# One running total for two spans in the segment-sum walk of a two-layer graph network

## The chip, the cores and the metric

One core of a Trainium2 chip runs the whole program in one launch. The metric is device time in microseconds (us): the median of three executions. A "span" in the profile's header is the time from the first to the last instruction of one profiled execution; in the walk described below a "span" is a piece of work. The text says "the execution" where the first could be meant.

## The reference

12500 nodes with 128 features (float32), 200000 edges sorted by destination. Two graph layers with a residual and a layer norm behind each.

```python
# layer 0, on x [12500, 128]
h = relu(x @ W_ft + b_ft); pos = h[:, :3]
dpos = pos[src] - pos[dst]; dist = norm(dpos); dist_norm = dist / max(dist)
dir_sum = sum(dpos / (dist + 1e-8))
transformed = h[src] @ W_conv + b_conv
for i in range(4):                       # four views
    v_rel = velocity_factor * min(dist_norm, v_obs[i])
    aberr = 1 / (1/sqrt(1 - v_rel**2) * (1 + v_rel * dir_sum))
    agg = segment_sum(transformed * aberr, dst, 12500)
    views.append(relu(batch_norm(agg)) * softmax(attention[i]))
z = relu(layer_norm(concat(views) @ W1 + b1)) @ W2 + b2
x = layer_norm(x + z)
# layer 1: degree-weighted segment_sum by src of relu(x @ W.T + b)[dst]
out = layer_norm(x + layer1(x))
```

The change lies in the line `agg = segment_sum(...)`, for all four views at once.

## The kernel before

The program is a row of stages with a barrier of all engines between them. The first stage (0 to 95 us) computes rows per node and, on VectorE in small pieces between its quads of tiles, some lists that the walk needs: `find_firsts` (L658), `find_steps` (L670 to L676), `keep_steps` (L680 to L683), and later the tests that decide whether the edges are sorted. A first walk over the edges (to some 1590 us) gathers the rows `transformed[src]` of most edges into `gathered` in DRAM and computes the distances. A short stage then computes `aberr` and loads ahead. The **second walk** (1622 to 2344 us) forms the segment sums, and the stage behind it reads them from `aggT` for the batch norm.

The second walk takes the edges in order of destination. A unit is 5 tiles of 128 edges (`TPU = 5`), a span is 2 units; there are 314 units (`NU`) and 157 spans (`NG`). A unit's destinations lie within 56 consecutive nodes (`WIN`), a span's within 112 (`SPAN`). Per unit:

- VectorE writes `put` (L1753), the 0/1 matrix of which edge falls on which of the 56 nodes, and `weighed` (L1761), `put` times the weights of three views; ScalarE does the fourth view in five activations (L1799);
- PE sums: `pw[56 nodes x 4 views] += row_in(tile).T @ weighed(tile)` over 5 tiles (L1832, two passes each), once the unit's weights are there; four banks `pw` go round;
- VectorE adds `pw` into the running total at the unit's offset (`add`, L1743), one unit pair late: the add for unit u-2 stands behind the weighing of unit u.

Per span, ScalarE starts a new running total with `shift` (L1811): it copies the last total, moved left by as many columns as the span's first node is ahead of the last span's, into the next of four rooms `total[h]` (`TOTALS = 4`, each `VIEWS` x 2 x 112 columns, the right half always zero). It waits until both units of the span before are added and until the store of the span four back has landed, which frees the room. SP stores the first 112 columns of a span's total to `aggT` (L1711). Spans overlap in nodes, so a later store overwrites columns of an earlier one with the more complete sum; therefore each store waits (`gate`, L103) until the store before it has landed. SP's queue holds, in this order for each span g: the wait for PE to have summed span g-8, the load of the rows of span g (L1521, into a ring of 8 buffers `row_in`), and the store of span g-4 (`STORE_LAG`).

The last 3 or 4 of a span's 10 tiles (`LATES = (3, 4)` by turns) are not loaded but gathered from `node_table` by GpSimd (L1528), one indirect DMA a tile, in a queue of its own: it waits for ScalarE's copy of the indices (L1535, staged 6 spans ahead of the span that ScalarE weighs) and for PE to be done with span g-8. The first 8 spans are loaded and gathered in the stage ahead of the walk. ScalarE's queue for a span is: indices (L1535), scales of the span two ahead (L1787, L1788), five activations for each unit, then `shift`.

Of the kernel before, what the change touches and what calls it, by code (L numbers as in the profile page):

```python
# [3 lines left out]

P = 128
F = 128
VIEWS = 4
ROW = 132
TPU = 5
WIN = 56  # L10
SPAN = 112
# [21 lines left out]
I32 = mybir.dt.int32  # L33
ALU = mybir.AluOpType
# [84 lines left out]
def resnorm_gnn(nc, x, src, dst, edge_weight, W_ft, b_ft, W_conv, b_conv, velocity_factor,  # L119
# [6 lines left out]
    UE = TPU * P  # L126
    NU = 2 * -(-E // (2 * UE))
    NG = NU // 2
    FU = E // UE
    TAIL = (E - FU * UE) // TPU  # L130
    assert TAIL * TPU == E - FU * UE and TAIL % 32 == 0 and NU - FU <= 2
# [41 lines left out]
    with top:  # L173
        def tensor(ctx, name, shape, dt=FP32):
            return ctx.enter_context(nc.sbuf_tensor(name, shape, dt))
# [59 lines left out]
        span_base = tensor(top, "span_base", [1, NG], I32)  # L235
        span_step = tensor(top, "span_step", [1, NG], I32)
# [82 lines left out]
        with ExitStack() as ctx:  # L319
# [23 lines left out]
            node_i = tensor(ctx, "node_i", [P, BLOCKS], I32)  # L343
            over = tensor(ctx, "over", [P, 5])
            steps = tensor(ctx, "steps", [1, NG])
            worst = tensor(ctx, "worst", [P, 1])
            worst_all = tensor(ctx, "worst_all", [1, 1])
            win_first_f = tensor(ctx, "win_first_f", [1, BLOCKED])
# [272 lines left out]
            def _(dve):  # L621
# [46 lines left out]
                def find_steps():  # L668
# [7 lines left out]
                    chain.link(nc.vector.tensor_tensor(steps[:, 1:NG], first2[:, 1:NG], first2[:, 0:NG - 1],  # L676
                                                       ALU.subtract))

                def keep_steps():
                    nc.vector.tensor_scalar(span_step[:, :], steps[:, :], 0.0, float(SPAN), ALU.max, ALU.min)  # L680
                    nc.vector.tensor_copy(unit_base[:, :], first[:, :])
                    nc.vector.tensor_copy(span_base[:, :], first2[:, :])
                    nc.vector.tensor_copy(unit_off[:, :], offset[:, :])  # L683

                def small_constants():
                    dve.wait_ge(constants, 2)
# [73 lines left out]
                def body(q):  # L760
                    add_bias(q)
                    if q.c == 1:
                        small_constants()
                    if q.c == FIRST_ROUND - 2:
                        cast_rows(0)
                    if q.c == FIRST_ROUND - 1:
                        cast_rows(1)
                    if q.c == dst_at:
                        find_firsts()
                    if q.c == dst_at + 1:  # L770
                        find_steps()
                    if q.c == dst_at + 2:
# [901 lines left out]
        with nc.If(is_sorted()):  # L1674

            with ExitStack() as ctx:
                ALL = RING
                AHEAD = 2
                STORE_LAG = 4
                put = [tensor(ctx, f"w_put{b}", [P, TPU, WIN]) for b in range(4)]  # L1680
                weighed = [tensor(ctx, f"w_weighed{b}", [P, TPU, VIEWS, WIN]) for b in range(4)]
                total = [tensor(ctx, f"w_total{h}", [P, VIEWS, 2 * SPAN]) for h in range(TOTALS)]
                pw = [bank(ctx, f"w_pw{b}", [P, VIEWS, WIN]) for b in range(4)]
                scales = [bank(ctx, f"w_scales{s}", [P, VIEWS + 1, 2 * TPU]) for s in range(TOTALS)]
                scales_held = sem(ctx, "w_scales_held")
# [9 lines left out]
                RR = -(-NG // ALL)  # L1695
                RLAST = NG - ALL * (RR - 1)

                def units(i, spans):

                    for s in range(spans):  # L1700
                        for a in range(2):
                            yield ALL * i + s, s, 2 * (ALL * i + s) + a, 2 * s + a

                @block.sync
                def _(sp):
                    def store(g, h):
# [17 lines left out]
                    for g in range(NG - STORE_LAG, NG):  # L1724
                        store(g, g % TOTALS)
                    sp.wait_ge(stored, 16 * NG)

                @block.vector
                def _(dve):
                    for h in range(TOTALS):  # L1730
                        nc.vector.memset(total[h][:, :, :], 0.0).then_inc(totals_cleared, 1)
                    dve.wait_ge(totals_cleared, TOTALS)

                    def add(g, h, a, b):

                        off = dve.value_load(unit_off[0:1, bass.ds(2 * g + a, 1)], min_val=0,
                                             max_val=SPAN - WIN)
# [5 lines left out]
                        nc.vector.tensor_tensor(total[h][:, :, bass.ds(off, WIN)],  # L1743
                                                total[h][:, :, bass.ds(off, WIN)], pw[b][:, :, :], ALU.add)\
                            .then_inc(unit_added, 1)

                    def weigh(i, spans):
                        for g, s, u, b in units(i, spans):
# [17 lines left out]
                            last.then_inc(by_vector, 1)  # L1766

                            if not (isinstance(g, int) and g == 0):
                                add(g - 1, (s - 1) % TOTALS, b % 2, (b - 2) % 4)

                    rounds(dve, RR, weigh, RLAST, ALL)
                    for a in range(2):
                        add(NG - 1, (NG - 1) % TOTALS, a, (2 * (NG - 1) + a) % 4)

                @block.scalar
                def _(act):
# [29 lines left out]
                    def shift(g, h):  # L1806

                        step = act.value_load(span_step[0:1, bass.ds(g, 1)], min_val=0, max_val=SPAN)
# [7 lines left out]
                    act.wait_ge(totals_cleared, TOTALS)  # L1816
                    rounds(act, RR - 1, weigh, ALL, ALL)
                    weigh(RR - 1, RLAST)

# [1530 lines left out]
```

## Time and profile before

| | us |
|---|---|
| median of 3 runs | 4047.23 (4041.81 to 4056.73) |
| the profiled execution | 4053.78 |
| its span, first to last instruction | 4052.2 |
| its mean granted TensorE clock | 0.930 |

| engine | busy us | share |
|---|---|---|
| PE (TensorE matmul) | 3308.9 | 82% |
| DVE (VectorE) | 3124.5 | 77% |
| ACT (ScalarE) | 2832.1 | 70% |
| POOL (GpSimd) | 2715.2 | 67% |

How to read it: the shares are means over stages with different limits, so no stage's bound can be taken from them. In a row of a group, "x157 | 89.0, 567 | 185.6 <-DMA ..." means 157 instructions, 89.0 us busy in all, 567 ns one, and 185.6 us for which the engine stood idle just ahead of them, with what ended most of it. SPq rows are DMA issues of SP's queue.

### The profile page before, as it was taken

To read this page: it belongs to the slowest core of one execution; us is meant where nothing else is said; L and a number is where in the kernel's file an instruction comes from. 1 tells how busy PE (TensorE), PEld (TensorE's weight loads), DVE (VectorE), ACT (ScalarE), POOL (GpSimd) and SP (SyncE) were. 2 spreads that over 40 slices of the span, in tenths; PEclk is the share of its full clock that TensorE was granted. 3 is DMA by queue.
4 is the path that set the end of the run, shared out by engine and by line. 5 is a ranking of instruction groups with operands and counts; after the bars stand their busy time and mean duration, and the time that the engine had idled before them with its cause. 6 is when DMAs were issued, how large, how long until landed. Compare 5 with 4: busy or idle time off the path is not lost. (4 is left out here: it accounts for less than half of the span.)

```text
span 4052.2 us, 112775 instructions
## 1 busy us (share of the span) xinstructions
PE 3308.9 (82%) x30227; PEld 3058.4 (75%) x30227; DVE 3124.5 (77%) x9490; ACT 2832.1 (70%) x6989; POOL 2715.2 (67%) x2871
## 2 busy tenths in 40 slices
PE   7777777777888880888888808984999999999998
PEld 5666666666777670888888807874999999999998
DVE  4888888888888888877777776874777777777776
ACT  4777778777778771777777604445777787878776
POOL 1677777777777773677777500776777777777775
PEclk9889999999888885999999959997999999999999
DMA  6444444444444442687878785874333333333332
GB/s 165 135 117 117 120 120 118 118 121 122 119 118 124 119 121 59 156 203 199 201 199 203 184 260 170 249 234 113 76 75 74 74 74 74 74 74 74 74 74 55
DMA packets 607943, 522.77 MB, mean 129 GB/s; under 512 B 336465, under 2 KB 501665, under 8 KB 607833
## 3 DMA queue, kind: packets, MB, share of 16 engines
q1 hardware_dynamic: 471000, 296.84, 26.6%
q0 software_dynamic: 91248, 188.95, 20.3%
q10 hardware_dynamic: 45585, 35.71, 2.8%
q8 instruction: 46, 0.75, 0.1%
q14 instruction: 64, 0.52, 0.0%
HBM read 343.60 MB, written 177.59 MB: 129 GB/s over the span
## 5 line engine op out<-in xcount | busy, mean ns | idle before, releaser
L998 POOL DMA_INDIRECT w_src_row<-node_table,w_at_src x1021 | 967.7, 948 | 329.8 <-issue 293.7
L2704 POOL DMA_INDIRECT edge_room<-h_table,g_at_dst x980 | 938.0, 957 | 319.1 <-issue 268.5
L1832 PE MATMUL w_pw<-w_weighed,w_row_in 128*128 128x224 f32 x3140 | 625.7, 356 | 129.5 <-ACT w_weighed L1799 127.5
L1832 PEld LDWEIGHTS w_pw<-w_weighed,w_row_in 128*128 128x128 f32 x3140 | 585.4, 190 | 169.8 <-issue 163.9
L1528 POOL DMA_INDIRECT w_row_in<-node_table,w_at_late x549 | 526.7, 959 | 248.6 <-issue 148.6
L2843 PE MATMUL g_ps<-edge_room,g_same 128*128 128x129 f32 x3920 | 481.4, 278 | 0.0
L2843 PEld LDWEIGHTS g_ps<-edge_room,g_same 128*128 128x128 f32 x3920 | 454.2, 192 | 0.0
L2939 DVE TENSOR_TENSOR g_pick<-g_sp,node_f 128x1024 bf16<-128x1024 f32 x196 | 239.4, 1222 | 261.8 <-PE g_sp L2807 242.6
L2927 DVE TENSOR_SCALAR g_same<-iota_f,g_lo,g_record 128x256 f32<-128x256 f32 x1176 | 408.5, 414 | 8.9 <-DVE g_lo L2917 8.8
L2855 PE MATMUL g_ps<-edge_room,g_win_same 128*128 128x129 f32 x3136 | 392.8, 278 | 1.8 <-ACT edge_room L2756 1.8
L1170 PE MATMUL w_rec<-w_vals,w_hot_wide 128*128 128x112 f32 x3140 | 386.8, 278 | 0.0
L1799 ACT ACTIVATE w_weighed<-w_put,aberr_room 128x56 f32<-128x56 f32 x1570 | 382.7, 327 | 5.1 <-DVE w_put L1753 3.7
L1054 ACT ACTIVATE w_apart<-w_pr,w_neg_p 56x512 bf16<-56x512 f32 (+1 forms) x471 | 288.0, 611 | 134.8 <-PE w_pr L1131 112.8
L2269 POOL DMA_INDIRECT early_room<-h_low,pre_at x196 | 187.9, 958 | 276.4 <-DMA h_low<-h 216.9
L2855 PEld LDWEIGHTS g_ps<-edge_room,g_win_same 128*128 128x128 f32 x3136 | 365.6, 191 | 2.0 <-issue 2.0
L1170 PEld LDWEIGHTS w_rec<-w_vals,w_hot_wide 128*128 128x128 f32 x3140 | 362.7, 192 | 0.0
L2721 ACT ACTIVATE src_lo<-iota_f,g_neg_lo 128x256 bf16<-128x256 f32 x784 | 334.1, 500 | 28.8 <-issue 28.8
L2730 ACT ACTIVATE g_win_same<-src_hi,g_win_record 128x256 f32<-128x256 bf16 x784 | 334.1, 496 | 9.9
L2821 PE MATMUL g_pw<-g_held_part,g_pick 128*128 128x128 bf16 x4704 | 296.3, 220 | 43.8 <-DVE g_pick L2939 29.7
L1761 DVE TENSOR_TENSOR w_weighed<-w_put,w_scales 128x840 f32<-128x840 f32 x314 | 322.9, 1028 | 10.8
L2821 PEld LDWEIGHTS g_pw<-g_held_part,g_pick 128*128 128x128 bf16 x4704 | 276.5, 98 | 54.8 <-DVE g_pick L2939 38.6
L1058 ACT ACTIVATE w_pick<-w_apart,w_one_c 56x512 bf16<-56x512 bf16 (+1 forms) x471 | 306.3, 650 | 15.4
(325 smaller groups left out, 6367.2 us busy)
## 6 DMA issues: line engine op xcount, KB each, us to landing
gathered<-w_src_row SPq DMA_DIRECT2D x79, 462.0 KB
w_row_in<-gathered SPq DMA_DIRECT2D x79, 462.0 KB
aggT<-w_total SPq DMA_DIRECT2D x157, 224.0 KB
gathered<-w_src_row SPq DMA_DIRECT2D x78, 396.0 KB
w_row_in<-gathered SPq DMA_DIRECT2D x78, 396.0 KB
aggT<-w_zeros ACTq DMA_DIRECT2D x157, 159.5 KB
a_in<-aggT SPq DMA_DIRECT2D x50, 500.0 KB
a_again<-aggT SPq DMA_DIRECT2D x24, 1024.0 KB
```

The costliest lines, as they stand in the source:

```text
L998: pool.indirect_dma_start(src_row[q.h][:, k, :], None, node_table, bass.IndirectOffsetOnAxis(ap=at_src[q.h][:, k:k + 1], axis=0),).then_in ...
L1170: last = nc.tensor.matmul(rec[:, :, :], hot_wide[q.h][:, t, :], vals[q.h][:, :, t, :], start=(opens and t == 0), stop=(closes(q) and t == ...
L1528: pool.indirect_dma_start(row_in[s][:, 2 * TPU - m + a, :], None, node_table, bass.IndirectOffsetOnAxis(ap=at_late[s][:, a:a + 1], axis=0) ...
L1799: last = nc.scalar.activation(weighed[b % 4][:, k, v, :], put[b % 4][:, k, :], ACT.Copy, scale=aberr[:, v, bass.ds(u * TPU + k, 1)])
L1832: last = nc.tensor.matmul(pw[b % 4][:, :, :], row_in[s][:, b % 2 * TPU + k, 0:F], weighed[b % 4][:, k, :, :], start=(k == 0), stop=(k == T ...
L2704: pool.indirect_dma_start(h_row[r][:, j, 0:F], None, h1_table, bass.IndirectOffsetOnAxis(ap=at_dst[r][:, j:j + 1], axis=0),).then_inc(rows ...
L2721: last = nc.scalar.activation(apart[:, j, :], iota_f[:, :], ACT.Abs, bias=neg_lo[q.h][:, r * PW + j:r * PW + j + 1])
L2730: last = nc.scalar.activation(win_same[e][:, j, :], equal[:, j, :], ACT.Copy, scale=win_record[q.h][:, r * PW + j, 1:2])
L2821: last = nc.tensor.matmul(pw[e][:, j, :], pick[e][:, j, i, :], held_part[k][:, r * PW + j, i, :], start=(i == 0 and k == 0), stop=(i == BL ...
L2843: last = nc.tensor.matmul(ps[q.h][t][:, :], same[r][:, j, t * P:(t + 1) * P], rows_of(q, r, j), start=(r == 0 and j == 0), stop=False, ski ...
L2855: last = nc.tensor.matmul(ps[q.h][t][:, :], win_same[e][:, j, t * P:(t + 1) * P], win_row[e][:, j, :], start=False, stop=(r == PARTS - 1 a ...
L2927: last = nc.vector.tensor_scalar(same[r][:, j, :], iota_f[:, :], lo[r][:, j:j + 1], record[r][:, j, 1:2], ALU.is_equal, ALU.mult)
```

## The change

Two spans, 4 units, make a pair: 79 pairs, the last of one span. They share one running total of 224 columns. `shift` and `store` run once a pair, over 224 columns; the rooms for totals are two in place of four, each twice as wide. SP stores pair n when it has loaded span 2n+5, in the second span of a pair. The lists of the first stage are formed for pairs: `find_pairs` is added behind `find_steps`, and `keep_steps` keeps its results.

```diff
@@ find_pairs, new, called behind find_steps
+                def find_pairs():
+                    nc.vector.tensor_scalar(
+                        pair_first[:, 0:FP],
+                        first2[:, 0:2 * FP].rearrange("p (g a) -> p g a", a=2)[:, :, 0],
+                        float(N - 2 * SPAN), None, ALU.min)
+                    nc.vector.memset(pair_steps[:, 0:1], 0.0)
+                    if NP > FP:
+                        nc.vector.tensor_scalar(pair_first[:, FP:NP], first2[:, NG - 1:NG],
+                                                float(N - 2 * SPAN), None, ALU.min)
+                    chain.link(nc.vector.memset(pair_off[:, :], 0.0))
+                    nc.vector.tensor_tensor(
+                        pair_off[:, 0:4 * FP].rearrange("p (g a) -> p g a", a=4),
+                        first[:, 0:4 * FP].rearrange("p (g a) -> p g a", a=4),
+                        pair_first[:, 0:FP].unsqueeze(2).to_broadcast([1, FP, 4]), ALU.subtract)
+                    if NP > FP:
+                        nc.vector.tensor_tensor(
+                            pair_off[:, 4 * FP:NU], first[:, 4 * FP:NU],
+                            pair_first[:, FP:NP].to_broadcast([1, NU - 4 * FP]), ALU.subtract)
+                    chain.link(nc.vector.tensor_tensor(
+                        pair_steps[:, 1:NP], pair_first[:, 1:NP], pair_first[:, 0:NP - 1], ALU.subtract))
...
@@ the second walk
-                STORE_LAG = 4
+                PAIR_LAG = 2
+                SUMS = 2
...
-                total = [tensor(ctx, f"w_total{h}", [P, VIEWS, 2 * SPAN]) for h in range(TOTALS)]
+                total = [tensor(ctx, f"w_total{h}", [P, VIEWS, 4 * SPAN]) for h in range(SUMS)]
...
+                def pair(i, s):
+
+                    n = ALL // 2 * i + s // 2
+                    units = 4 * (n + 1)
+                    return Pair(n, s // 2 % SUMS, min(units, NU) if isinstance(units, int) else units)
...
@@ SP
-                        base = sp.value_load(span_base[0:1, bass.ds(g, 1)], min_val=0, max_val=N - SPAN)
-                        gate(sp, unit_added, 2 * (g + 1), store_passed)
-                        gate(sp, stored, 16 * g, store_passed)
-                        sp.dma_start(aggT[:, :, bass.ds(base, SPAN)], total[h][:, :, 0:SPAN])\
+                        base = sp.value_load(pair_base[0:1, bass.ds(p.n, 1)], min_val=0,
+                                             max_val=N - 2 * SPAN)
+                        gate(sp, unit_added, p.units, store_passed)
+                        gate(sp, stored, 16 * p.n, store_passed)
+                        sp.dma_start(aggT[:, :, bass.ds(base, 2 * SPAN)], total[p.h][:, :, 0:2 * SPAN])\
...
-                            if not (isinstance(g, int) and g < STORE_LAG):
-                                store(g - STORE_LAG, (s - STORE_LAG) % TOTALS)
+                            if s % 2 == 1:
+                                p = pair(i, s - 2 * PAIR_LAG)
+                                if not (isinstance(p.n, int) and p.n < 0):
+                                    store(p)
...
@@ VectorE, add
-                        if a == 0:
-                            dve.wait_ge(shifted, g + 1)
+                        if a == 0 and not odd:
+                            dve.wait_ge(shifted, p.n + 1)
                         else:
-                            dve.wait_ge(unit_added, 2 * g + 1)
+                            dve.wait_ge(unit_added, 2 * g + a)
...
@@ ScalarE
-                            if b % 2 == 1:
-                                shift(g, s % TOTALS)
+                            if b % 4 == 1:
+                                shift(pair(i, s))
...
-                        after(act, unit_added, 2 * g)
-                        after(act, stored, 16 * (g - TOTALS + 1))
-                        nc.scalar.copy(total[h][:, :, 0:SPAN], total[h - 1][:, :, bass.ds(step, SPAN)])\
+                        after(act, unit_added, 4 * p.n)
+                        after(act, stored, 16 * (p.n - SUMS + 1))
+                        nc.scalar.copy(total[p.h][:, :, 0:2 * SPAN],
+                                       total[p.h - 1][:, :, bass.ds(step, 2 * SPAN)])\
                             .then_inc(shifted, 1)
```

## Rows read from the trace of the kernel before

**Rows 1.** Everything that writes or reads w_total: count, ns min/median/max, first and last start.

```profile
L1743 DVE TENSOR_TENSOR w_total<-w_total,w_pw x314: 378/388/392, 1632.4 to 2329.4; 128x224 f32 x157
L1711 SPq DMA_DIRECT2D aggT<-w_total x157: 546/577/693, 1635.4 to 2336.7; - x157
```

**Rows 2.** Busy time by engine (count), clock, DMA share, GB/s; the walk.

```profile
1635.00:2330.00 695.00, 618.93 (x3118) 579.00 (x3117) 550.58 (x933) 504.24 (x2161) 492.61 (x521) 1.00 0.79 196
```

**Rows 3.** Groups by line, the walk, 1635 to 2330 us: count | busy, ns | idle before.

```profile
L1832 PE MATMUL w_pw<-w_weighed,w_row_in 128*128 128x224 f32 x3118 | 619.1, 355 | 75.3 <-ACT w_weighed L1799 73.4 <-DVE w_weighed L1761 1.1 <-issue 0.3
L1528 POOL DMA_INDIRECT w_row_in<-node_table,w_at_late x521 | 492.6, 946 | 232.2 <-issue 140.4 <-PE w_pw L1832 76.4 <-ACT w_at_late L1535 15.4
L1761 DVE TENSOR_TENSOR w_weighed<-w_put,w_scales 128x840 f32<-128x840 f32 x310 | 318.8, 1028 | 10.6
L1753 DVE TENSOR_TENSOR w_put<-count_f,w_scales 128x280 f32<-128x280 f32 x310 | 135.9, 438 | 4.3 <-issue 4.3
L1743 DVE TENSOR_TENSOR w_total<-w_total,w_pw 128x224 f32 x313 | 121.4, 388 | 129.8 <-ACT w_total L1811 107.4 <-issue 7.8 <-PE w_pw L1832 4.6
L1811 ACT COPY w_total<-w_total 128x448 f32 x156 | 88.5, 567 | 185.6 <-DMA aggT<-w_total 180.7 <-DVE w_total L1743 4.6
```

**Rows 4.** Waits of the DMA queue of SP, 1700 to 2250 us.

```profile
SPq L103 <- DMA aggT<-w_total: 227.0, 121, 3.0
```

**Rows 5.** Timeline, SP, from 1902 us (start, us).

```profile
1903.03 0.58 SPq L1711 DMA_DIRECT2D aggT<-w_total  x1
1907.65 0.58 SPq L1711 DMA_DIRECT2D aggT<-w_total  x1
```

**Rows 6.** Timeline, ScalarE, same stretch.

```profile
1902.93 0.57 ACT L1811 COPY w_total<-w_total 128x448 f32 x1 [1.60 <-DMA aggT<-w_total]
...
1903.73 2.43 ACT L1799 ACTIVATE w_weighed<-w_put,aberr_room 128x56 f32<-128x56 f32 x10
```

**Rows 7.** Timeline, ScalarE, the start of the walk.

```profile
1635.25 0.57 ACT L1811 COPY w_total<-w_total 128x448 f32 x1 [0.79 <-DVE w_total L1743]
...
1643.61 2.65 ACT L1799 ACTIVATE w_weighed<-w_put,aberr_room 128x56 f32<-128x56 f32 x10
...
1688.30 0.57 ACT L1811 COPY w_total<-w_total 128x448 f32 x1 [0.23 <-DVE w_total L1743]
```

**Rows 8.** GpSimd's gathers: the whole group, then first and last of the walk's timeline.

```profile
L1528 POOL DMA_INDIRECT w_row_in<-node_table,w_at_late x549 | 526.7, 959 | 248.6 <-issue 148.6
1636.95 0.95 POOL L1528 DMA_INDIRECT w_row_in<-node_table,w_at_late  x1 [59.06 <-PE w_pw L1832]
...
2301.81 0.94 POOL L1528 DMA_INDIRECT w_row_in<-node_table,w_at_late  x1 [0.30 <-issue]
```

**Rows 9.** Timeline of the end: VectorE's last add, SP's last stores.

```profile
2329.40 0.39 DVE L1743 TENSOR_TENSOR w_total<-w_total,w_pw 128x224 f32 x1 [1.51 <-PE w_pw L1832]
...
2330.26 0.55 SPq L1711 DMA_DIRECT2D aggT<-w_total  x1
2333.83 0.55 SPq L1711 DMA_DIRECT2D aggT<-w_total  x1
2336.68 0.56 SPq L1711 DMA_DIRECT2D aggT<-w_total  x1
```

**Rows 10.** DMA, 2332 to 2342 us in 40 columns of 0.25 us.

```profile
GB/s 278 23 0 0 0 0 0 0 0 0 0 0 219 315 303 81 0 0 0 0 0 0 0 84 310 314 208 2 0 0 0 0 0 0 0 0 0 164 33 0
```

**Rows 11.** DMA, 2344 to 2400 us, the loads of 1000-byte runs behind the walk.

```profile
DMA packets 18932, 18.39 MB, mean 328 GB/s; under 512 B 565, under 2 KB 18930, under 8 KB 18930
```

**Rows 12.** Groups by form, ScalarE: a copy of 1024 columns.

```profile
L2774 ACT CAST g_held_part<-g_held 128x1024 bf16<-128x1024 f32 x12 | 12.2, 1042 | 1.4 <-DVE g_held L3013 1.1
```

**Rows 13.** Timeline, VectorE, first stage: find_steps and the next quad.

```profile
66.50 0.47 DVE L672 TENSOR_TENSOR offset<-first 1x314 f32<-1x314 f32 x1
...
68.60 0.17 DVE L641 COPY pos_grid<-pr 128x6 f32<-128x6 f32 x1 [1.28 <-issue]
```

**Rows 14.** DMA issues by line, of an indirect DMA: count, us to landing.

```profile
early_room<-h_low,pre_at POOLq DMA_INDIRECT x196, 3.4
```

More of the change, by code:

```diff
@@ L2 @@
 from concourse import mybir
+from collections import namedtuple
 from contextlib import ExitStack
@@ L128, in resnorm_gnn @@
     NG = NU // 2
+    FP = NG // 2
+    NP = NG - FP
     FU = E // UE
@@ L234, in resnorm_gnn @@
         unit_base = tensor(top, "unit_base", [1, NU], I32)
-        span_base = tensor(top, "span_base", [1, NG], I32)
-        span_step = tensor(top, "span_step", [1, NG], I32)
+        pair_base = tensor(top, "pair_base", [1, NP], I32)
+        pair_step = tensor(top, "pair_step", [1, NP], I32)
         unit_off = tensor(top, "unit_off", [1, NU], I32)
@@ L345, in resnorm_gnn @@
             steps = tensor(ctx, "steps", [1, NG])
+            pair_first = tensor(ctx, "pair_first", [1, NP])
+            pair_off = tensor(ctx, "pair_off", [1, NU])
+            pair_steps = tensor(ctx, "pair_steps", [1, NP])
             worst = tensor(ctx, "worst", [P, 1])
@@ L677, in find_steps @@
                                                        ALU.subtract))
+                def find_pairs():
[18 more added lines that the diff above has]
+                        pair_steps[:, 1:NP], pair_first[:, 1:NP], pair_first[:, 0:NP - 1], ALU.subtract))
                 def keep_steps():
-                    nc.vector.tensor_scalar(span_step[:, :], steps[:, :], 0.0, float(SPAN), ALU.max, ALU.min)
+                    nc.vector.tensor_scalar(pair_step[:, :], pair_steps[:, :], 0.0, float(2 * SPAN), ALU.max,
+                                            ALU.min)
                     nc.vector.tensor_copy(unit_base[:, :], first[:, :])
-                    nc.vector.tensor_copy(span_base[:, :], first2[:, :])
-                    nc.vector.tensor_copy(unit_off[:, :], offset[:, :])
+                    nc.vector.tensor_copy(pair_base[:, :], pair_first[:, :])
+                    nc.vector.tensor_copy(unit_off[:, :], pair_off[:, :])
                 def small_constants():
@@ L771, in body @@
                         find_steps()
+                        find_pairs()
                     if q.c == dst_at + 2:
@@ L1696, in resnorm_gnn @@
                 RLAST = NG - ALL * (RR - 1)
+                Pair = namedtuple("Pair", "n h units")
+                def pair(i, s):
+                    n = ALL // 2 * i + s // 2
+                    units = 4 * (n + 1)
+                    return Pair(n, s // 2 % SUMS, min(units, NU) if isinstance(units, int) else units)
                 def units(i, spans):
@@ L1705, in _, with store @@
                 def _(sp):
-                    def store(g, h):
-                        base = sp.value_load(span_base[0:1, bass.ds(g, 1)], min_val=0, max_val=N - SPAN)
-                        gate(sp, unit_added, 2 * (g + 1), store_passed)
-                        gate(sp, stored, 16 * g, store_passed)
-                        sp.dma_start(aggT[:, :, bass.ds(base, SPAN)], total[h][:, :, 0:SPAN])\
+                    def store(p):
+                        base = sp.value_load(pair_base[0:1, bass.ds(p.n, 1)], min_val=0,
[3 more added lines that the diff above has]
+                        sp.dma_start(aggT[:, :, bass.ds(base, 2 * SPAN)], total[p.h][:, :, 0:2 * SPAN])\
                             .then_inc(stored, 16)
@@ L1719, in load, with add @@
                                 load_early_rows(sp, g, s)
-                            if not (isinstance(g, int) and g < STORE_LAG):
-                                store(g - STORE_LAG, (s - STORE_LAG) % TOTALS)
+                            if s % 2 == 1:
+                                p = pair(i, s - 2 * PAIR_LAG)
+                                if not (isinstance(p.n, int) and p.n < 0):
+                                    store(p)
                     rounds(sp, RR, load, RLAST, ALL)
-                    for g in range(NG - STORE_LAG, NG):
-                        store(g, g % TOTALS)
-                    sp.wait_ge(stored, 16 * NG)
+                    for n in range(FP - PAIR_LAG, NP):
+                        store(pair(0, 2 * n))
+                    sp.wait_ge(stored, 16 * NP)
                 @block.vector
                 def _(dve):
-                    for h in range(TOTALS):
+                    for h in range(SUMS):
                         nc.vector.memset(total[h][:, :, :], 0.0).then_inc(totals_cleared, 1)
-                    dve.wait_ge(totals_cleared, TOTALS)
-                    def add(g, h, a, b):
+                    dve.wait_ge(totals_cleared, SUMS)
+                    def add(g, p, odd, a, b):
                         off = dve.value_load(unit_off[0:1, bass.ds(2 * g + a, 1)], min_val=0,
-                                             max_val=SPAN - WIN)
+                                             max_val=2 * SPAN - WIN)
                         dve.wait_ge(unit_summed, 2 * g + a + 1)
-                        if a == 0:
-                            dve.wait_ge(shifted, g + 1)
-                        else:
-                            dve.wait_ge(unit_added, 2 * g + 1)
-                        nc.vector.tensor_tensor(total[h][:, :, bass.ds(off, WIN)],
-                                                total[h][:, :, bass.ds(off, WIN)], pw[b][:, :, :], ALU.add)\
+                        if a == 0 and not odd:
+                            dve.wait_ge(shifted, p.n + 1)
+                        else:
+                            dve.wait_ge(unit_added, 2 * g + a)
+                        nc.vector.tensor_tensor(total[p.h][:, :, bass.ds(off, WIN)],
+                                                total[p.h][:, :, bass.ds(off, WIN)], pw[b][:, :, :], ALU.add)\
                             .then_inc(unit_added, 1)
@@ L1768, in weigh @@
                             if not (isinstance(g, int) and g == 0):
-                                add(g - 1, (s - 1) % TOTALS, b % 2, (b - 2) % 4)
+                                add(g - 1, pair(i, s - 1), (s - 1) % 2, b % 2, (b - 2) % 4)
                     rounds(dve, RR, weigh, RLAST, ALL)
                     for a in range(2):
-                        add(NG - 1, (NG - 1) % TOTALS, a, (2 * (NG - 1) + a) % 4)
+                        add(NG - 1, pair(0, NG - 1), (NG - 1) % 2, a, (2 * (NG - 1) + a) % 4)
                 @block.scalar
@@ L1802, in weigh, with shift @@
                             last.then_inc(by_scalar, 1)
-                            if b % 2 == 1:
-                                shift(g, s % TOTALS)
-                    def shift(g, h):
-                        step = act.value_load(span_step[0:1, bass.ds(g, 1)], min_val=0, max_val=SPAN)
-                        after(act, unit_added, 2 * g)
-                        after(act, stored, 16 * (g - TOTALS + 1))
-                        nc.scalar.copy(total[h][:, :, 0:SPAN], total[h - 1][:, :, bass.ds(step, SPAN)])\
+                            if b % 4 == 1:
+                                shift(pair(i, s))
+                    def shift(p):
+                        step = act.value_load(pair_step[0:1, bass.ds(p.n, 1)], min_val=0, max_val=2 * SPAN)
+                        after(act, unit_added, 4 * p.n)
+                        after(act, stored, 16 * (p.n - SUMS + 1))
+                        nc.scalar.copy(total[p.h][:, :, 0:2 * SPAN],
+                                       total[p.h - 1][:, :, bass.ds(step, 2 * SPAN)])\
                             .then_inc(shifted, 1)
@@ L1815, in _ @@
                         hold_scales(g, g)
-                    act.wait_ge(totals_cleared, TOTALS)
+                    act.wait_ge(totals_cleared, SUMS)
                     rounds(act, RR - 1, weigh, ALL, ALL)
```

## The prediction, made ahead of the result

> **What bounds the kernel now.** I read the profile in the order: engines by stretch, groups by line inside the second walk, waits, then short timelines of the store chain and of GpSimd's gathers. The change touches only the second walk (first add 1632.4, last store issue 2336.7 us [rows 1]) and a few one-row instructions of the first stage, so everything is read there.
>
> The page's busy shares don't name the bound. Over the walk PE is busy for 618.9 of 695 us, VectorE for 550.6 and ScalarE for 504.2, at a granted clock of 1.00 [rows 2], so the clock plays no part. The groups by line show who loses time: the shift (L1811) stands idle ahead of itself for 185.6 us, 180.7 of them for the DMA aggT<-w_total, and VectorE's add (L1743) then waits 107.4 us for the shift [rows 3]. SP waits 227.0 us in 121 times for that same DMA [rows 4]. The timeline shows the chain: a store is issued at 1903.03 and the next at 1907.65 [rows 5], and ScalarE's shift starts with the first of them (1902.93), its 1.60 us of idle time ended by the landing of a store [rows 6]. Every store waits until the one before has landed, and a shift waits until its room is free, so the landing of a 224 KB store sets the beat: (2336.7 - 1635.4)/156 = 4.495 us a span [rows 1]. Before this chain is late, the shifts come faster: from 1635.25 to 1688.30 there are 14 steps of 3.79 us, and their idle time is short and ended by VectorE [rows 7]. That is the pace of the engines without the stores.
>
> There is a second bound right beside it. GpSimd gathers 3 or 4 late tiles a span. A gather starts every 1.25 us where nothing else holds it: 0.946 us busy [rows 3] and 0.30 us ahead of it [rows 8]. 549 gathers over 157 spans [rows 1, 8] are 3.5 a span, so 4.37 us a span, just under the 4.495 of the stores. 28 of the 549 were issued ahead of the walk (521 are left [rows 3]): a lead of 8 spans. From 1636.95 to 2301.81 are 664.9 us; 520 steps of 1.25 us are 650. So GpSimd lost only 15 us in the whole walk, some of it to ScalarE's late indices (15.4 us of idle time that they ended, with the usual 0.30 us of each gather in it [rows 3]): that is when it was as far ahead as the ring allows. The last gather starts 27.6 us ahead of the last add (2329.40 [rows 9]): the lead is still unspent at the end.
>
> **The change part by part.**
>
> *Stores.* 157 stores of 448-byte runs become 79 of 896-byte runs, each still waiting for the one before. Alone on the DMA engines a store's bytes move within four columns of 0.25 us, some 0.9 us at up to 315 GB/s, and start 1.2 us behind the issue (issued at 2333.83, first bytes in the column from 2335.0) [rows 9, 10]; from issue to next issue it is 3.57 us alone (2330.26 to 2333.83 [rows 9]), 4.495 us on the mean in the walk. Doubling bytes adds 0.9 us alone, and at most the whole store again. The pair store therefore takes 4.5 us alone, 5.4 to 5.7 in the walk, with bounds of 4.495 (runs cost nothing) and 8.99 (everything doubles). I take 5.7. A pair has 2 x 4.37 = 8.74 us by GpSimd's pace and 7.56 by the engines' pace. The store chain drops out, with 3.0 us to spare a pair; only the upper bound, 8.99, would leave it the bound.
>
> 448-byte stores move at up to 315 GB/s [rows 10], loads in 1000-byte runs at a mean of 328 GB/s [rows 11], so short runs seem to cost nothing here, and twice the bytes take twice the 0.9 us. The Trainium skill ("DMA: Bandwidth & Descriptors", Specifications) has it otherwise: a transfer under 512 B is read, modified and written back and falls short of line rate. By that rule the longer runs would gain, the pair store would move in the same 0.9 us, and the sum below would be 0.9 us larger; the rows speak against it.
>
> *Shifts.* 157 copies of 128x448 in 0.567 us [rows 3] become 79 of 128x896. A 128x1024 copy takes 1.042 us [rows 12]; between the two, 896 takes 0.94 us. ScalarE has less work in all: 89 to 74 us. But one shift is 0.37 us longer, and VectorE's first add of a pair waits for it. Between the last add of a pair and the first of the next VectorE makes put and weigh, 0.44 + 1.03 us [rows 3], which cover 0.94 us and 0.2 us of signalling. ScalarE is busy for 504.2 us over some 156 spans [rows 2], 3.23 us each, 6.46 a pair with two shifts of 0.567; with one of 0.94 it is 6.3. In the first spans a group of ten activations takes 2.65 us in place of 2.43 [rows 6, 7], which makes 6.7. Both are under 7.56. Bounds: nothing, to 0.37 us a pair, 0.19 a span, which puts the engines' pace at 3.97; still under 4.22 (rival A), so nothing of it reaches the end.
>
> *Two rooms in place of four.* The shift of pair n waits for the landing of store n-2, which is issued as soon as the last add of pair n-2 is made. That add is 8.74 us ahead of when shift n is wanted; the landing takes 5.7. Three microseconds of cover remain. If it were gone, the shift would stand in ScalarE's queue ahead of the indices of late tiles, the scales and the weights of the next unit, VectorE's add and PE would stop behind it, and each us would cost 78 us in the walk.
>
> *SP's queue.* Loads of rows stand in order with the stores. Before, the load of span g+1 is issued once span g-4 is added; after, two loads follow each pair store, once the span 5 and 6 ahead of their own is added. A load is 7 or 6 tiles of 66 KB and is wanted four or more spans (17 us) later. It costs nothing; DMA share 0.79 at 196 GB/s [rows 2] is 0.81 at GpSimd's pace, and the loads of the next stage run at 328 GB/s [rows 11], so there is room.
>
> *Stage one.* find_pairs adds seven or eight one-row instructions to VectorE. The longest of find_steps, over 1x314, takes 0.47 us, and VectorE is then idle for 1.28 us ahead of the next quad [rows 13]. The new ones hold one of that size, one of half and small ones, about 1.2 us: 0 of cost, at most 1.2 if that cover fails.
>
> *What is late next: GpSimd.* With the store chain gone, PE runs at up to 3.78 us a span and eats the lead of 8 spans at 0.4 to 0.6 us a span; the gathers land a few us behind their issue, which uses up part of that lead, so after some 40 to 60 spans it waits for each gather. Last gather: 1636.95 + 520 x 1.25 = 2287.0. Its landing: 3.4 us behind the issue, as for the one kind of indirect DMA that has a median [rows 14] (bounds 2 and 6). Three late tiles on PE: 6 passes of 618.9/3118 = 0.199 us [rows 2] = 1.2 us. Signal and add: 0.2 + 0.4. Last add ends at 2292.2, against 2329.8 now: 37.6 us earlier.
>
> *The tail.* Now four stores are still queued at the last add, and the last is issued 6.9 us behind it, at 2336.68 [rows 9]. After: the store of pair 77 is issued some 3 gathers ahead of the last add, at 2288.6, and takes to 2294; then the last pair goes, 42.7 us earlier than now, and lands 0.9 us slower. Sum: 42.7 - 0.9 = 41.8, say 42 us. The profiled execution took 4053.78 us (span 4052.2), 6.5 over the median of 4047.23. Taken off the median: 4005 us. The unknowns, from the rows: GpSimd keeps its 15 us of losses (4020), or lands in 2 us with the store at its lower bound (4002); and the three runs before spread by 15 us.
>
> **The rivals.**
>
> A, the engines don't keep ahead of GpSimd. The last add stands at 1632.4 + 156.5 x pace; GpSimd is the bound only if that pace is under 4.22. Longer shifts, waits at pair borders and gathers that land late in fuller DMA engines could hold 4.35: last add 2313, 17 us earlier, and 4 to 5 us of tail: 4026, with 4.25 to 4.43 giving 4010 to 4038. For it: PE has 20 passes of 0.199 us, up to 3.98 us of work a span [rows 2]. Against: 14 spans at 3.79 at the start [rows 7], with stores and gathers running.
>
> B, nothing changes: a pair store takes twice a single one, near 8.99 us, since what delays a store are the loads and gathers queued among its packets. The price is nil: 4040 to 4050. Against: of the 3.57 us that a store takes alone only 0.9 are bytes [rows 9, 10].
>
> C, slower: with two rooms only, a pair store of over 8.99 us holds the shift, and through ScalarE's queue all engines. At 10 us a pair the walk takes 156 x (5.0 - 4.495) = 79 us more: 4126. It decides from 8.99 us on; nothing in the rows comes close, the longest single wait of SP being 3.0 us [rows 4].
>
> D, GpSimd isn't the bound: the walk runs at 3.78, last add 2224, 105 us less: 3940. Against: a gather takes 1.25 us and 520 of them in 650 of the 665 us [rows 8].
>
> **How the numbers follow.** Forecast 0.72, A 0.14, B 0.05, C 0.06, D 0.03. The forecast's own range is 3995 to 4020; with A taken in, 3995 to 4032 leaves out B, C, D and the rim of A, under 2 in 10. Half a per cent, 20 us, is about what can be told from no change: below 4027 are the forecast, D and over half of A, 0.83; within it the rest of A and B, 0.11; slower C, 0.06.
>
> **What would show it.** In the profile after: 79 stores and 79 shifts, the shift near 0.94 us with VectorE's add as its releaser and not the DMA; SP's wait for aggT gone or small; GpSimd's gathers at 1.25 us with no waits for indices, the last near 2287; PE's idle time ahead of L1832 put down to w_row_in's gathers (or to issue) in place of ScalarE; the last add within 6 us of the last gather; the walk's last store issue near 2294. Wrong: shifts still ended by the DMA (B, C), or a last add over 15 us behind the last gather (A).

## The result, and the profile after

The changed kernel takes 4009.36 us (median of 4, 4007.75 to 4010.69) against 4046.39 us for the kernel before on the same chip: the ratio is 0.9905, with a 95% interval of 0.9885 to 0.9924. That is 37 us less; 42 us were forecast. The profiled execution took 4010.69 us, its span is 4009.1 us.

Everything that writes or reads `w_total`, after (count, duration in ns, first and last start in us):

```profile
L1784 DVE TENSOR_TENSOR w_total<-w_total,w_pw x314: 378/388/392, 1627.8 to 2288.7; 128x224 f32 x157
L1852 ACT COPY w_total<-w_total x79: 923/942/945, 1624.9 to 2285.1; 128x896 f32 x79
L1750 SPq DMA_DIRECT2D aggT<-w_total x79: 547/567/700, 1634.1 to 2289.4; - x79
L1772 DVE MEMSET w_total<- x2: 1552/1552/1552, 1618.4 to 1620.2; 128x1792 f32 x2
```

Against [rows 1] there are 79 stores and 79 shifts, and the adds run from 1627.8 to 2288.7 in place of 1632.4 to 2329.4: 660.9 us in place of 697.0. The groups by line of the walk (1635 to 2300 us), and then in a row of their own its busy times, clock, DMA share and GB/s (1635 to 2285 us):

```profile
L1874 PE MATMUL w_pw<-w_weighed,w_row_in 128*128 128x224 f32 x3091 | 603.1, 357 | 50.7 <-DMA w_row_in<-node_table,w_at_late 50.5
L1557 POOL DMA_INDIRECT w_row_in<-node_table,w_at_late x518 | 489.9, 946 | 159.2 <-issue 149.7 <-PE w_pw L1874 8.0 <-ACT w_at_late L1564 1.5
L1784 DVE TENSOR_TENSOR w_total<-w_total,w_pw 128x224 f32 x310 | 120.1, 387 | 96.7 <-PE w_pw L1874 75.2 <-issue 14.7 <-ACT w_total L1852 0.2
L1852 ACT COPY w_total<-w_total 128x896 f32 x77 | 72.5, 941 | 81.4 <-DVE w_total L1784 78.8 <-issue 1.9
```

```profile
1635.00:2285.00 650.00, 599.36 (x3075) 582.73 (x3075) 541.80 (x923) 491.89 (x2067) 489.90 (x518) 0.99 0.72 209
```

Where [rows 3] had 180.7 us of the shift's idle time ended by a landing of aggT, there is none: the shift waits 78.8 us for VectorE's add, and VectorE waits for the shift 0.2 us in place of 107.4. What holds the adds now is PE (75.2 us), and what holds PE is the landing of gathers (50.5 of its 50.7 us of idle time), as its own timeline shows too (start, us; in brackets the idle time before and its releaser):

```profile
1634.82 149.12 PE L1874 MATMUL w_pw<-w_weighed,w_row_in 128*128 128x224 f32 x783
1784.88 7.83 PE L1874 MATMUL w_pw<-w_weighed,w_row_in 128*128 128x224 f32 x40 [0.93 <-DMA w_row_in<-node_table,w_at_late]
1794.01 7.83 PE L1874 MATMUL w_pw<-w_weighed,w_row_in 128*128 128x224 f32 x40 [1.30 <-DMA w_row_in<-node_table,w_at_late]
```

PE runs 149 us of this stretch without a pause, eats the lead of eight spans, and from 1784.9 us on stops about once a pair (x40 are the passes of two spans) for the landing of a gather. GpSimd keeps its beat: of its 159.2 us of idle time 149.7 are the usual 0.30 us ahead of each gather, and 9.5 are waits for PE and ScalarE. SP, whose queue waited for aggT for 227.0 us [rows 4], now waits only for adds (first line, SP's waits, 1700 to 2250 us). The second part is the end of the walk:

```profile
SPq L104 <- DVE w_total L1784: 312.9, 60, 9.0
```

```profile
2282.54 0.94 POOL L1557 DMA_INDIRECT w_row_in<-node_table,w_at_late  x1 [0.30 <-issue]
...
2288.70 0.39 DVE L1784 TENSOR_TENSOR w_total<-w_total,w_pw 128x224 f32 x1 [1.80 <-PE w_pw L1874]
...
2289.38 0.55 SPq L1750 DMA_DIRECT2D aggT<-w_total  x1
...
2297.32 0.64 SPq L2129 DMA_DIRECT2D a_in<-aggT  x1
```

The last add stands 6.2 us behind the last gather (27.6 before), the last store 0.7 us behind the last add (7.3 before, [rows 9]). From the clearing of the totals to the next stage's first load the walk takes 2297.3 - 1618.4 = 678.9 us. Before it took 722.1 (1622.6, and the load at 2344.67): 43.2 us less. The stages ahead of it are 4.2 us shorter in this profile and those behind it 4.3 us longer. No edit touches them but `find_pairs`, and the changed kernel's other two profiles clear the totals at 1618.4 and 1620.7 us, so a few us are no more than the spread from profile to profile.

### The profile page after: what moved, and what is told of

It is laid out like the page before. It is cut to its first block and busy times, and to the rows that moved or that the text cites. A ratio compares the mean times of both kernels' runs of the same rounds, so it can differ in the third digit from the quotient of the medians.

```text
span 4009.1 us, 111478 instructions
## 1 busy us (share of the span) xinstructions
PE 3292.1 (82%) x30227; PEld 3066.2 (76%) x30227; DVE 3128.8 (78%) x9495; ACT 2825.1 (70%) x6911; POOL 2716.5 (68%) x2871
## 5 line engine op out<-in xcount | busy, mean ns | idle before, releaser
L1874 PE MATMUL w_pw<-w_weighed,w_row_in 128*128 128x224 f32 x3140 | 614.2, 357 | 104.8 <-ACT w_weighed L1840 54.2
L1874 PEld LDWEIGHTS w_pw<-w_weighed,w_row_in 128*128 128x128 f32 x3140 | 596.5, 192 | 122.4 <-DMA w_row_in<-node_table,w_at_late 64.8
L1087 ACT ACTIVATE w_pick<-w_apart,w_one_c 56x512 bf16<-56x512 bf16 (+1 forms) x471 | 306.3, 650 | 15.4
```

The costliest lines, as they stand in the source:

```text
L1874: last = nc.tensor.matmul(pw[b % 4][:, :, :], row_in[s][:, b % 2 * TPU + k, 0:F], weighed[b % 4][:, k, :, :], start=(k == 0), stop=(k == T ...
```

## The experiments

My theory: before, the walk's beat is the landing of one store after another; after, it is GpSimd's 1.25 us a gather. The rivals: GpSimd (or the engines' pace) was the bound both times; it is the rooms, the number of shifts or the number and run length of the DMAs that count. All runs are held against the kernel before on their own chip. Beside the result and on chip 4 (half bytes, two rooms, the second run of the ring of 12) the kernel before takes 4046 us; on chip 9 (one gather fewer, the first run of the ring of 12) and chip 6 (the three kernels with halves and doubled stores) it takes 4068. The changed kernel takes 4009 us in the result, 4008 on chip 6 and 4007 on chip 4; on chip 9 it was not run.

**One gather fewer a span.** From span 8 on, in the kernel before and in the changed one. The tile that is left out keeps the rows of an earlier span, so the sums of both kernels are incomplete.

```diff
-            for a in range(m):
+            for a in range(m - skip):
...
-                        gather_late_rows(pool, s)
+                        gather_late_rows(pool, s, 1)
...
-                        act.wait_ge(late_in[s], 16 * LATES[s % 2] * i)
+                        act.wait_ge(late_in[s], 16 * (LATES[s % 2] - 1) * i + 16)
...
-                                    pe.wait_ge(late_in[s], 16 * LATES[s % 2] * (i + 1))
+                                    pe.wait_ge(late_in[s], 16 * (LATES[s % 2] - 1) * (i + 1) + 16)
```

> The kernel before, with one late tile a span left ungathered in the walk from span 8 on (the tile holds old rows, so part of the sum is wrong). Leaves 2 or 3 gathers a span, 3.1 us by 1.25 each. Store chain sets the beat before (my theory): the shift still waits for the landing of aggT, a span still takes 4.3 to 4.5 us, time within 25 us of the kernel before (4020 to 4047). Rival, GpSimd was the bound before too and the change gained in some other way: 60 us or more off, under 3990.

> The changed kernel with the same gather left out. GpSimd is the bound after the change (my theory): the walk falls to the pace of VectorE and PE, 3.8 to 4.0 us a span, last add near 2230 to 2250, time 3955 to 3975, 35 to 55 us under the changed kernel. Rival, the longer shift, pair borders or full DMA engines hold the pace: within 10 us of the changed kernel, 4000 to 4015.

Measured: 0.9955 (0.9938 to 0.9971) of the kernel before for the first, 4049.15 us; 0.9689 (0.9673 to 0.9705) for the second, 3943.31 us. The adds of each (everything that touches w_total), first of the kernel before, then of the changed one:

```profile
L1743 DVE TENSOR_TENSOR w_total<-w_total,w_pw x314: 378/389/393, 1629.9 to 2325.0; 128x224 f32 x157
```

```profile
L1784 DVE TENSOR_TENSOR w_total<-w_total,w_pw x314: 378/389/392, 1632.1 to 2226.7; 128x224 f32 x157
```

149 gathers less, 186 us of GpSimd's time, shorten the new walk from 660.9 to 594.6 us, 3.80 us a span, the pace that the engines showed at the start [rows 7]. Against the changed kernel on chip 6 (4008.05, below; the kernel before takes 4068 us on both chips) that is 65 us, more than the 35 to 55 I expected: the engines' pace with pair shifts is no worse than 3.80. In this kernel PE is never idle, so that pace is PE's own (1635 to 2300 us):

```profile
L1874 PE MATMUL w_pw<-w_weighed,w_row_in 128*128 128x224 f32 x3118 | 591.9, 353 | 0.0
```

The kernel before gains only 18.5 us, within the 25 expected and far from the rival's 60: its shift still waits 179.9 us for the landing of aggT (180.7 before). But 18.5 us is more than its interval allows for nothing, and its walk of 695.1 us must not be held against the 697.0 of the result's chip. On its own chip the kernel before has no trace; its variant with the ring of 12 (below), which takes as long there as it does, has one, with stores (2351.1 - 1634.2)/156 = 4.596 us apart, where those of the kernel with fewer gathers are (2333.2 - 1632.9)/156 = 4.489 us apart. So a gather less a span seems to make each landing 0.1 us shorter, 17 us over the walk. The chain stays the bound of the old walk, GpSimd is that of the new one; the gathers reach the old one only through the landings.

**A ring of 12 spans of rows**, which lets GpSimd make 14 more gathers ahead of the walk.

```diff
-        RING = 8
+        RING = 12
-        LATE_AHEAD = 6
+        LATE_AHEAD = 10
```

> The kernel before with a ring of 12 spans of rows in place of 8, indices staged 10 spans ahead in place of 6: 14 more gathers are made ahead of the walk. Theory: nothing, since stores set the beat: 4035 to 4050. Rival (GpSimd the bound before): 17 us less, 4030.

> The changed kernel with the ring of 12. Theory: 14 gathers of 1.25 us fewer stand in the walk, so it ends 17 us earlier, 3992 (3988 to 3998). Rival (engines' pace holds the walk): no change, 4005 to 4012; a ring that large can also take a few us more to fill.

> The changed kernel with the ring of 12 spans and indices staged 10 ahead, against the changed kernel on the same chip. 14 fewer gathers in the walk would give 17 us; ScalarE stood still for 5.2 us once a round of 12 spans in the first look, and that took back some: 5 to 12 us under the changed kernel.

The kernel before gains nothing: 1.0007 (0.9997 to 1.0016). The changed kernel: 0.9832 (0.9816 to 0.9849) in the first, 4002.34 us, above the 3988 to 3998 expected and without the changed kernel beside it, and in the second, with it, 3996.47 us against 4007.25 (0.9872, 0.9855 to 0.9889, against 0.9906, 0.989 to 0.9923): 11 us less, and so the fastest of the kernels that leave no work out. The 17 us of 14 gathers are not all there. GpSimd does end earlier by them: from the clearing of the totals to its last gather are 2267.3 - 1621.1 = 646.2 us, in the changed kernel beside it 2282.0 - 1618.4 = 663.6. But the clearing is 2.7 us later, and the last add stands 10.4 us behind the last gather in place of 6.1, which leaves 10.4 of the 17.4. PE hasn't eaten its lead at the end, and no longer waits for gathers but for ScalarE (1635 to 2300 us):

```profile
L1874 PE MATMUL w_pw<-w_weighed,w_row_in 128*128 128x224 f32 x3109 | 606.3, 359 | 36.5 <-ACT w_weighed L1840 36.5
```

The idle time of ScalarE ahead of its copies of the indices (L1564) in the second run, with the number of times, and two of these copies from its timeline:

```profile
  issue: 49.8, 10
```

```profile
1721.49 0.19 ACT L1564 COPY w_at_late<-src_i 128x3 int32 x1 [4.76 <-issue]
...
1772.89 0.19 ACT L1564 COPY w_at_late<-src_i 128x3 int32 x1 [5.42 <-issue]
```

It stands still ten times for about 5 us, once a loop round of 12 spans (the two are 51.4 us apart, 12 x 4.3), and waits for nothing that the trace shows. PE's waits stand behind these: 3.43 and 4.09 us at 1723.41 and 1774.82. With the round of 8 spans there is no such row. In the kernel before with the ring of 12 the ten stops take 24.9 us. What ScalarE waits for in them stays open.

**Which part of a store costs.** The changed kernel with its pair store cut in two halves of 112 columns, one behind the other's landing (all shifts and rooms as changed); the same with both halves issued at once; and with the whole pair store made twice, one behind the other. Beside them the changed kernel itself. The diff is the first of the three; in the second the gate stands ahead of the loop, without `16 * part`, and in the third both parts store all 224 columns. The other waits for `stored` count 32 a pair.

```diff
-                        gate(sp, stored, 16 * p.n, store_passed)
-                        sp.dma_start(aggT[:, :, bass.ds(base, 2 * SPAN)], total[p.h][:, :, 0:2 * SPAN])\
-                            .then_inc(stored, 16)
+                        for part in range(2):
+                            gate(sp, stored, 32 * p.n + 16 * part, store_passed)
+                            sp.dma_start(aggT[:, :, bass.ds(base + SPAN * part, SPAN)],
+                                         total[p.h][:, :, SPAN * part:SPAN * (part + 1)])\
+                                .then_inc(stored, 16)
```

> The changed kernel itself, on the chip of the three below, so that they can be held against it. 35 to 50 us under the kernel before (0.9905 measured): 0.988 to 0.992 of it.

> The changed kernel, but a pair's 224 columns go out as two stores of 112, the second issued when the first has landed; shifts and rooms stay as changed. Theory (the number of landings in a row is what cost the time): 2 x 4.5 us a pair, the walk is back at 4.45 to 4.5 us a span, time within 10 us of the kernel before, and ScalarE's shift waits for the landing again. Rival (fewer shifts, or the adds into one total, gave the time): stays at 0.99 of the kernel before.

> As the kernel with two halves, but both halves are issued together and only the next pair waits for them. Same bytes, runs and number of DMAs. Theory: 4.5 us plus some 0.9 us of bytes and 0.6 us of issue a pair, under 8.74, so GpSimd stays the bound: within 5 us of the changed kernel. Rival (short runs or the number of DMAs cost the time): near the kernel before.

> The changed kernel with each pair store issued twice in a row, the second when the first has landed (the same values, so the result stays). It measures what a pair store takes under load and the price of rival C. Theory: 5.4 to 5.7 us each, 11 us a pair, 5.4 to 5.7 us a span, +180 to +230 us over the changed kernel. If a pair store takes less (4.5 us): 9 us a pair, near the kernel before. If doubling the bytes doubled the landing (9 us each): 18 us a pair, +700 us.

| | us | of the kernel before | interval |
|---|---|---|---|
| changed kernel | 4008.05 | 0.9852 | 0.9835 to 0.9868 |
| halves, one behind the other | 4111.49 | 1.0107 | 1.009 to 1.0124 |
| halves at once | 4010.25 | 0.986 | 0.9843 to 0.9876 |
| whole store twice, one behind the other | 4144.31 | 1.0199 | 1.018 to 1.0217 |

The changed kernel's own expectation (0.988 to 0.992) missed because the kernel before is 22 us slower on this chip. The halves at once cost nothing that can be told, though they are as many DMAs with as short runs as the kernel before has. Put one behind the other, the same DMAs take back the whole gain and more. So it is that the stores wait for each other's landings that costs the time, not the number of shifts, rooms or DMAs. The stores of the halves, the shift's idle time there by line, and the stores of the doubled kernel:

```profile
L1751 SPq DMA_DIRECT2D aggT<-w_total x158: 541/547/698, 1635.0 to 2391.9; - x158
```

```profile
L1854 ACT COPY w_total<-w_total 128x896 f32 x69 | 64.9, 940 | 164.6 <-DMA aggT<-w_total 159.8 <-DVE w_total L1786 4.8
```

```profile
L1751 SPq DMA_DIRECT2D aggT<-w_total x158: 541/544/704, 1631.8 to 2423.7; - x158
```

157 steps give 4.82 us for each half and 5.04 us for each whole pair store: 224 KB more cost 0.22 us under this load. My expectation for the halves (2 x 4.5, near the kernel before) was 43 us too low. Part of that is waits for the adds (SP's waits, 1700 to 2350 us), of which the kernel before has none [rows 4]:

```profile
SPq L104 <- DVE w_total L1786: 22.0, 21, 2.5
```

The rest I put down to the two row loads of 429 KB on the mean that now stand together ahead of every second store: in SP's timeline the store of 1904.84 us, behind two loads, is followed by the next after 5.1 us, and that one, ahead of the next loads, after 4.0. The whole walk doesn't bear this out: from 1700 to 2370 us the steps behind the loads are 5.03 us on the mean and the others 4.71, and in the doubled kernel it is the other way round, 4.76 and 5.41. Why a landing in these two kernels takes longer than 4.5 us stays open. For the doubled store I had expected 180 to 230 us over the changed kernel, from 5.4 to 5.7 us a store; it is 136 us. That is also the measured price of rival C's case: with 10.1 us of landings a pair the kernel is 76 us slower than the one before (79 were worked out for 10.0).

**Two single edits of the kernel before**: half the bytes a store (the other columns never reach aggT, so its sums are incomplete), and two rooms for totals (all users of `total` then take the span modulo 2).

```diff
-                        sp.dma_start(aggT[:, :, bass.ds(base, SPAN)], total[h][:, :, 0:SPAN])\
+                        sp.dma_start(aggT[:, :, bass.ds(base, WIN)], total[h][:, :, 0:WIN])\
...
-                total = [tensor(ctx, f"w_total{h}", [P, VIEWS, 2 * SPAN]) for h in range(TOTALS)]
+                total = [tensor(ctx, f"w_total{h}", [P, VIEWS, 2 * SPAN]) for h in range(2)]
...
-                        after(act, stored, 16 * (g - TOTALS + 1))
+                        after(act, stored, 16 * (g - 1))
```

> The kernel before with stores of 56 columns in place of 112 (224-byte runs, half the bytes; the other columns stay out of aggT, so the sums are incomplete). It tells what of a landing is bytes. By the stores alone on the DMA engines (0.9 us of 3.57 are bytes) theory says 0.4 us less a landing: the chain falls to 4.1 us, under GpSimd's 4.37, the last add at 2300 or so, 20 to 40 us off the kernel before. Rival, bytes don't count at all (two halves took 4.84 us each, a whole pair store 5.06, under load): 0 to 10 us off.

> The kernel before with two rooms for totals in place of four; stores and shifts once a span as before. Theory: the chain of landings sets the beat with two rooms as with four, since a shift may wait for a store two spans back, which was issued 2 x 4.45 us ahead and lands in 4.5: within 10 us of the kernel before. Rival (rooms are what the change paid for): 50 us or more slower, as the lag of four spans is gone.

> The changed kernel beside its variant with the ring of 12: 0.984 to 0.992 of the kernel before.

Two rooms alone: 0.9995 (0.9985 to 1.0005), no change, so the rooms neither cost nor gave. Half the bytes: 0.9904 (0.9887 to 0.992), 40 us off, as much as the changed kernel (0.9906) without any pairing. Its stores:

```profile
L1711 SPq DMA_DIRECT2D aggT<-w_total x157: 546/577/693, 1630.3 to 2292.2; - x157
```

4.243 us a landing in place of 4.495 (0.4 us less was expected, it is 0.25): a quarter of a microsecond per link of a chain of 157 is worth 40 us, and it puts the chain where GpSimd's 521 gathers end. The shift still waits for aggT there (118.7 us of idle time), so this kernel stands at both bounds, the changed one at GpSimd's alone. The bytes of a link count too, then: here 112 KB less give 0.25 us, above 224 KB more cost 0.22, and no run says why the two prices differ.

## Why the prediction was right, and where its steps missed

- *The store chain drops out and GpSimd becomes the bound*: as forecast, and shown by the pair with fewer gathers and by the halves. PE caught up with GpSimd 150 us into the walk, some 40 spans; 40 to 60 were said.
- *Last gather*: 520 x 1.25 = 650 us behind the first were said; 2282.5 - 1630.9 = 651.6 measured (ScalarE's indices cost 1.5 us in place of 15.4).
- *From last gather to last add*: 5.2 us to the end of the add were said, 6.6 us measured (2282.54 to 2289.09): landing and passes together were taken 1.4 us too short. *The tail*: the last store was to be issued 1.8 us behind the end of the last add; it is issued 0.3 behind it. The sum for the walk, 42 us, came out at 43.2.
- *The engines' pace* was read as 3.78 us a span, with 20 passes of 0.199 us, 3.98 us, as an argument for rival A. With a gather less, PE is never idle and takes 3.80 us a span, 0.190 a pass: the 0.199 came from a stretch in which PE kept stopping.
- *The shift* takes 0.942 us (0.94 said) and is covered: VectorE waits 0.2 us for it.
- *The pair store was mis-sized*, on the safe side. I took 5.7 us under load and 4.5 alone. Under load it is 5.04; alone, in the doubled kernel's tail, stores are issued at 2417.03, 2420.40 and 2423.66, 3.3 us apart. The 3.57 us of a single one that I started from is the larger of two such steps, the next is 2.85 [rows 9]; the last stores of the kernel with halves, 224 KB each, stand 3.16, 3.16 and 2.97 us apart. So alone the double bytes cost some 0.2 us, not 0.9. The term "twice the bytes take twice the 0.9 us" is where it fails. The bytes of the last two pair stores alone, in columns of 0.25 us from 2286 us:

```profile
GB/s 0 0 204 391 366 387 373 115 0 0 0 0 0 0 0 0 0 0 194 376 380 376 387 122 0 0 0 0 0 0 0 0 0 131 33 0 0 0 0 0
```

They move at 366 to 391 GB/s and take 1.2 us, where 448-byte runs reached 315 and took some 0.75 us [rows 10] (339 at most in the last stores of the kernel with halves). In the walk the DMA share fell from 0.79 at 196 GB/s [rows 2] to 0.72 at 209, where I had worked out 0.81. So longer runs do make the bytes cheaper, by a tenth to a fifth; I had set that rule of the Trainium skill ("DMA: Bandwidth & Descriptors", Specifications) aside on a comparison of stores with loads, but the loads' 328 GB/s [rows 11] is not what stores with long runs reach. This case agrees with its direction. A pair store as short as one single store, as I had read the rule, is not seen. The sum hardly hangs on it.
- *find_pairs* runs from 65.88 to 67.21 us, 1.3 us, and fills VectorE's idle time ahead of the next quad (L647 at 67.24) to the last; the first stage isn't longer.
- *42 against 37 us*: the walk's sum was made against one profiled execution, which was 7 us slower than the median, while the profiled one after is 1 us slower than its median; the two spans differ by 43.1 us, the walks by 43.2. On chip 6, where the kernel before takes 4068 us, the change is worth 60 us. I had not seen that the time before hangs on the chip through the landing, while GpSimd's pace doesn't. The kernel before has no trace on the slower chips, but its variant with the ring of 12, as slow as it on chip 9, bears this out: its stores are 4.596 us apart in place of 4.495, 15.6 us over the walk, and its profiled span is 14.5 us longer than that of the kernel before. Why a landing takes longer there is not known.
- *The signs*: of the signs named ahead, the last add was to stand within 6 us of the last gather; it starts 6.2 us behind it. The last gather (2282.5) and the last store issue (2289.4) come ahead of the 2287 and 2294 said, as the walk started some 4 us earlier in this profile. The others came as said.

## What to carry to other kernels

Where each transfer waits for the landing of the one before, count the landings first: here 224 KB more cost 0.2 us and one landing fewer 4.5. But price the bytes too: in a chain of 157 links 0.25 us a link, from half the bytes, was worth as much as the whole change. Before sizing the gain, look for the next engine in line in the same rows; an engine with 75% busy time (GpSimd, 0.95 of every 1.25 us) can have no slack at all, and what is left of its lead at the end of the loop is part of the gain. Once a loop is bound by such an engine, give it work ahead of the loop, as the ring of 12 does, and look what is late next: there it was ScalarE, and 11 of the 17 us were left.

## What I had not expected of the hardware

- Alone, stores of 448 KB follow each other every 3.3 us and stores of 224 KB every 2.9 to 3.6 us (4.0 once, on chip 9), each waiting for the one before: the size hardly shows.
- In the loaded walk a store's landing took 4.5 us in the kernel before, 4.8 as a half and 5.0 as a whole pair store; neither its bytes nor its place behind the loads explains the whole of that.
- One gather less a span goes with landings 0.1 us shorter, in another engine's queue.
- A loop body of 12 spans costs ScalarE about 5 us of standstill a round in the changed kernel, half of that in the kernel before, ten times in the walk; one of 8 spans costs none.
- The kernel before differs by 22 us between chips (4046 and 4068), the changed one by 1 to 2 us.
